# Turning a TensorE branch round and moving a cast from VectorE to ScalarE in a gated feed-forward

## The chip, the core and the metric

The kernel runs on one core of a Trainium2 chip. The metric is the device time in microseconds (us) of one execution; a median of several executions is given where there are several. The engines are named as in the profile: PE (TensorE matmuls), PEld (its weight loads), DVE (VectorE), ACT (ScalarE), POOL (GpSimd), SP (SyncE, which issues the loads and stores here).

## The reference, cut to what matters

A block of a transformer with modulation: a layer norm, linear attention with 16 heads, a residual, a second layer norm and a gated feed-forward with integer weights, and a second residual. `x` is 2 x 512 x 256, the hidden width is 704. The change lies in the last step:

```
gate = silu(qlinear(h, wq_gate, s_gate))        # h: 2 x 512 x 256, wq_gate: 704 x 256 integers
up   = qlinear(h, wq_up, s_up)
x    = x + gb * qlinear(gate * up, wq_down, s_down)
# qlinear(x, wq, scale) = x @ ((wq - 128) * scale[:, None]).T
```

## The kernel before

Each of the two batch rows b has 512 tokens. The hidden width is cut into 6 pieces m of 128 (the last has 64 real rows, and its gate and up parts share one matmul). To keep single precision out of fast matmuls, every operand is a sum of a high half (rounded to the matmul's format) and a low half (what the rounding lost), and a product is made of hi x hi, lo x hi and hi x lo. Integer weights are exact in their high half, unless some weight is too wide; a count of such weights is made on the device, and PE and VectorE branch on it. With the usual inputs the count is zero, so the usual path is `ffn(False)`; `ffn(True)` holds the extra work with the low halves of the weights.

The gated part of the kernel goes through b and m in order:

- PE (`hidden`, line 1024): gate(b, m) = 4 matmuls of 512 columns, then up(b, m) = 4 more, each into a PSUM bank of its own. Eight banks go round; before a bank is filled again, PE waits for the last reader of what was in it (`wait_free`).
- ScalarE (`silu_out`, line 537): silu of the gate bank into `silu_ring` (in the rows exp_ring), two slots.
- VectorE (`gate_up`, line 779): the product silu x up into `gu_ring` (in the rows inc_ring), two slots; line 783: a copy of it rounded to the matmul's format, the high half `gu_hi` (in the rows work); for m = 5 line 786 the low half too.
- GpSimd (`gate_up_low`, line 422): the low half, `gu_ring` less `gu_hi`, for m = 0 to 4.
- PE: down(b, t) for four token tiles t, 11 matmuls each that read all high and low halves of that b. Those of b = 0 stand behind hidden(1, 2) to hidden(1, 5) (line 871), those of b = 1 at the end (line 1062): first m = 0 to 4 of two tiles, 20 matmuls, then the other 24, all of which stand behind the low half for m = 5.
- VectorE (`output`, lines 792 and 795) scales the result and adds the residual for b = 1, GpSimd (line 428) adds it for b = 0, and SP stores.

Between these lies the second norm of b = 1: its statistics come from `out_project(1)` ahead of the branch; GpSimd makes `rstd` (line 400), VectorE `neg_mean` and half of the normalised rows (lines 624, 627) ahead of its first product, ScalarE the other half (line 505) behind its first silu. PE turns them after hidden(0, 2) (line 912); then ScalarE (`h_out`, lines 513 and 517), VectorE (`h_split`, lines 642, 646, 648) and GpSimd (`h_low`, line 415) make the high and low halves that hidden(1, 0) reads.

Every engine works through its own list in the order in which the code issues it. The branch of PE is

```
            with pe.If(wide > 0):
                ffn(True)
            with pe.Else():
                ffn(False)
```

Of the kernel before, what the change touches and what calls it, by code (L numbers as in the profile page):

```python
# [30 lines left out]
MC = -(-HID // P)  # L31
# [17 lines left out]
RING = 2  # L49
# [53 lines left out]
def adaln_block(nc, x, Wq, Wk, Wv, Wo, wq_gate, s_gate, wq_up, s_up, wq_down, s_down, c, wmod, out):  # L103
    F32, F32R, I32 = mybir.dt.float32, mybir.dt.float32r, mybir.dt.int32
    ACT, ALU, AX = mybir.ActivationFunctionType, mybir.AluOpType, mybir.AxisListType

    ctx = ExitStack()
    with ctx:
# [71 lines left out]
        silu_ring, gu_ring = exp_ring, inc_ring  # L180
# [17 lines left out]
        def rows(m):  # L198

            return slice(0, TAIL if m == MC - 1 else P)  # L200
# [81 lines left out]
        gu_ready = sem("gu_ready")  # L282
# [176 lines left out]
        def _(act):  # L459
# [41 lines left out]
            def normalise(norm, b):  # L501

                act.wait_ge(neg_mean_ready, norm * B + b)
                for n in range(b * NT + NT // 2, (b + 1) * NT):
                    act.activation(xn[:, n, :], x_tok[:, n, :], ACT.Identity, bias=neg_mean[:, n:n + 1],
                                   scale=rstd[:, n:n + 1]).then_inc(xn_ready[1], 1)
# [22 lines left out]
            def silu_out(b, m):  # L529
# [7 lines left out]
                last = act.activation(silu_ring[r, i % RING, :], ps("gate", b, m)[r, :], ACT.Silu, scale=sgT[r, m:m + 1])  # L537
                last.then_inc(silu_ready, 1)

            def ffn_out(j):  # L540
                hi_of(ffn_hi_ready, ffn_T(ffn_hi, j), "ffnT", j)

# [39 lines left out]
            for b in range(B):  # L582
                for m in range(MC):
                    silu_out(b, m)
                    if (b, m) == (0, 0):
                        normalise(1, 1)
                    if (b, m) == (0, H1_AT):
                        h_out(1, 1)

# [2 lines left out]
        def _(dve):  # L592
# [177 lines left out]
            def gate_up(b, m):  # L770
# [8 lines left out]
                last = dve.scalar_tensor_tensor(gu_ring[r, i % RING, :], up, suT[r, m:m + 1], silu_ring[r, i % RING, :],  # L779
                                                ALU.mult, ALU.mult)  # L780
                last.then_inc(gu_ready, 1)
                dve.wait_ge(gu_ready, i + 1)
                dve.tensor_copy(gu_hi[b][r, m, :], gu_ring[r, i % RING, :]).then_inc(gu_hi_ready, 1)  # L783
                if m == MC - 1:
                    dve.wait_ge(gu_hi_ready, i + 1)
                    dve.tensor_tensor(gu_hi[b][TAIL:P, m, :], gu_ring[r, i % RING, :], gu_hi[b][r, m, :].bitcast(F32),
# [66 lines left out]
            for b in range(B):  # L853
                for m in range(MC):
                    if (b, m) == (0, 0):
                        normalise(1, 1)
                    gate_up(b, m)
                    if (b, m) == (0, H1_AT):
                        h_split(1, 1)
                    if b == 1 and m >= MC - NT:  # L860
                        output(0, m - (MC - NT))
            for t in range(NT):
# [4 lines left out]
        def _(pe):  # L867
# [278 lines left out]
            for p in range(NT // 2):  # L1146
                out_project(1, p)
            pe.wait_ge(ffn_hi_ready, 2 * FW // PIECE)
            with pe.If(wide > 0):
                ffn(True)  # L1150
            with pe.Else():
                ffn(False)


# [20 lines left out]
```

## Time and profile before

| | |
|---|---|
| median of 3 runs | 93.41 us (93.14, 93.41, 95.14) |
| profiled execution, its own time | 92.76 us |
| its span, first to last instruction | 90.8 us |
| busy in the span: PE, PEld | 80.6 us (89%), 69.9 us (77%) |
| DVE, ACT, POOL | 70.3 us (77%), 47.9 us (53%), 36.2 us (40%) |

The span is what the trace's clock counts; 1.96 us of the profiled execution's time lie around it. Times in the rows are us from the start of the span. A busy share is a mean over stages that wait for different things, so what the change touches is read from the stretch from 54.5 us on.

### The profile page before, as it was taken

The numbers are of one execution on the slowest core, as the hardware profiler recorded it, in microseconds if no ns is written. First come the engines' busy times: TensorE is split into PE (matmuls) and PEld (weight loads), VectorE is DVE, ScalarE is ACT, GpSimd is POOL, SyncE is SP. The second block draws the span as 40 slices with busy tenths as digits, with TensorE's granted clock in tenths as the row PEclk, the third lists the DMA queues.
The fourth block names the chain that finished last, engine by engine and source line by source line (L and its number), as shares of the span: only waits on it lengthen the run. The fifth ranks groups of instructions, "written<-read, shape, count | busy, mean of one in ns | idle before, by whom it ended". The sixth has DMA issues, their size and how long they took to land.

```text
span 90.8 us, 1579 instructions
## 1 busy us (share of the span) xinstructions
PE 80.6 (89%) x545; PEld 69.9 (77%) x545; DVE 70.3 (77%) x167; ACT 47.9 (53%) x96; POOL 36.2 (40%) x47
## 2 busy tenths in 40 slices
PE   5947698999789999989999994999999999999960
PEld 5935566586478989969989893888888899899950
DVE  2357899969795375979999499499999999748680
ACT  1304493895867888993249994565633232320000
POOL 6021050928999000000004050456928168994300
PEclk9999999999999999999999999999999999999997
DMA  1899999990000000000000000000000000013142
GB/s 27 222 343 372 410 367 307 316 247 0 0 0 4 4 0 0 0 0 7 0 0 0 0 7 7 0 7 0 0 4 0 0 0 0 0 61 112 46 165 85
DMA packets 7945, 7.08 MB, mean 78 GB/s; under 512 B 2944, under 2 KB 6912, under 8 KB 7936
## 3 DMA queue, kind: packets, MB, share of 16 engines
q1 hardware_dynamic: 7392, 6.96, 24.4%
q8 instruction: 6, 0.10, 0.4%
q10 hardware_dynamic: 544, 0.00, 0.3%
q14 instruction: 3, 0.02, 0.1%
HBM read 5.91 MB, written 1.05 MB: 77 GB/s over the span
## 4 chain that ended last, share of the span: by engine, by line
PE 65%; DVE 13%; DMA 6%; ACT 5%; issue 5%; SPq 2%; POOL 1%; ACTq 0%
PE bank L871 25%; PE bank L1024 22%; PE bank L1062 6%; DMA wm<-in_L_wmod 6%; PE bank L881 4%; PE bank L912 3%; DVE act_lo L648 2%; ACT exp_ring L487 2%; DVE k_tok L696 2%; DVE stats L606 1%; PE bank L889 1%; DVE xn L727 1%; ACT inc_ring L488 1%; POOL rstd L400 1%; SPq L338 1%
## 5 line engine op out<-in xcount | busy, mean ns | idle before, releaser
L422 POOL TENSOR_TENSOR work<-inc_ring,work 128x512 fp32r<-128x512 f32 x10 | 13.0, 1300 | 8.0 <-DVE work L783 8.0
L537 ACT ACTIVATE exp_ring<-bank,sgT 128x512 f32<-128x512 f32 (+1 forms) x12 | 8.2, 685 | 14.9 <-PE bank L1024 10.8
L400 POOL TENSOR_TENSOR rstd<-var_eps,neg_half 128x4 f32<-128x4 f32 x4 | 4.1, 1016 | 27.2 <-DVE var_eps L615 27.2
L1024 PE MATMUL bank<-act_hi,ffn_hi 128*128 128x512 f32 x44 | 13.5, 396 | 1.3 <-issue 1.3
L1024 PE MATMUL bank<-act_lo,ffn_hi 128*128 128x512 f32 x44 | 13.3, 391 | 0.0
L779 DVE SCALAR_TENSOR_TENSOR inc_ring<-bank,suT,exp_ring 128x512 f32<-128x512 f32 (+1 forms) x12 | 9.0, 747 | 2.0 <-ACT exp_ring L537 1.3
L871 PE MATMUL bank<-work,act_hi 128*128 128x256 f32 (+1 forms) x48 | 10.4, 325 | 0.1
L1024 PEld LDWEIGHTS bank<-act_hi,ffn_hi 128*128 128x128 f32 x44 | 7.9, 188 | 2.9 <-issue 1.5
L415 POOL TENSOR_TENSOR act_lo<-h_full,act_hi 128x512 fp32r<-128x512 f32 x4 | 6.0, 1488 | 10.4 <-ACT h_full L517 10.4
L1024 PEld LDWEIGHTS bank<-act_lo,ffn_hi 128*128 128x128 f32 x44 | 8.3, 188 | 1.8
L783 DVE CAST work<-inc_ring 128x512 fp32r<-128x512 f32 (+1 forms) x12 | 8.2, 681 | 0.4
L487 ACT ACTIVATE exp_ring<-bank 128x256 f32<-128x256 f32 (+1 forms) x12 | 5.4, 453 | 5.3 <-PE bank L871 2.3
L871 PEld LDWEIGHTS bank<-work,act_hi 128*128 128x128 f32 x48 | 7.3, 190 | 1.1 <-issue 0.3
L606 DVE BATCH_NORM_STATS2 stats<-x_tok 128x6 f32<-128x256 f32 x16 | 5.9, 416 | 2.8 <-DMA x_tok<-in_L_attn_x 2.7
L407 POOL TENSOR_SCALAR work<-w_int 128x512 fp32r<-128x512 int32 x9 | 6.6, 749 | 0.7 <-DMA w_int<-in_L_ffn_wq_up 0.7
L696 DVE SCALAR_TENSOR_TENSOR k_tok<-exp_ring,inc_ring 128x256 f32<-128x256 f32 x8 | 5.0, 639 | 1.8 <-ACT inc_ring L488 1.7
L871 PEld LDWEIGHTS bank<-ffn_hi,work 128*128 128x128 f32 x44 | 5.8, 189 | 0.3
L871 PE MATMUL bank<-ffn_hi,work 128*128 128x256 f32 x44 | 5.9, 283 | 0.0
L477 ACT ACTIVATE ffn_hi<-bank 128x512 fp32r<-128x512 f32 x9 | 4.9, 615 | 1.6 <-PE bank L881 1.6
L871 PE MATMUL bank<-work,act_lo 128*128 128x256 f32 (+1 forms) x24 | 5.7, 318 | 0.0
L488 ACT ACTIVATE inc_ring<-bank 128x256 f32<-128x256 f32 (+1 forms) x12 | 5.4, 453 | 0.0
L1062 PE MATMUL bank<-ffn_hi,work 128*128 128x256 f32 x44 | 5.4, 283 | 0.0
(97 smaller groups left out, 169.7 us busy)
## 6 DMA issues: line engine op xcount, KB each, us to landing
x_tok<-in_L_attn_x SPq DMA_DIRECT2D x4, 256.0 KB, 4.5
wm<-in_L_wmod SPq DMA_DIRECT2D x1, 1024.0 KB, 7.8
out<-qT SPq DMA_DIRECT2D x8, 128.0 KB, 1.8
w_int<-in_L_ffn_wq_down SPq DMA_DIRECT2D x1, 704.0 KB, 9.1
w_int<-in_L_ffn_wq_gate SPq DMA_DIRECT2D x1, 640.0 KB, 9.6
w_int<-in_L_ffn_wq_up SPq DMA_DIRECT2D x1, 640.0 KB, 10.3
wm<-in_L_wmod SPq DMA_DIRECT2D x2, 256.0 KB, 5.0
w_nat<-in_L_attn_Wk SPq DMA_DIRECT2D x1, 256.0 KB, 4.4
```

Source lines behind the costliest of these rows:

```text
L407: pool.tensor_scalar(nat_blocks(ffn_nat, j), nat_blocks(w_int, j), -float(ZERO_POINT), 1.0, ALU.add, ALU.mult).then_inc(ffn_nat_ready, 1)
L422: pool.tensor_tensor(gu_lo[b][:, m, :], gu_ring[:, i % RING, :], gu_hi[b][:, m, :].bitcast(F32), ALU.subtract).then_inc(gu_lo_ready, 1)
L487: act.activation(exp_ring[:, i % RING, 0:width], src, ACT.Exp).then_inc(exp_ready, 1)
L488: return act.activation(inc_ring[:, i % RING, 0:width], src, ACT.Copy, bias=1.0).then_inc(inc_ready, 1)
L537: last = act.activation(silu_ring[r, i % RING, :], ps("gate", b, m)[r, :], ACT.Silu, scale=sgT[r, m:m + 1])
L606: dve.bn_stats(stats[:, n, :], x_tok[:, n, :]).then_inc(bn_done, 1)
L696: dve.scalar_tensor_tensor(to, exp_ring[:, i % RING, 0:width], 1.0, inc_ring[:, i % RING, 0:width], ALU.min, ALU.max).then_inc(phi_ready, 1)
L779: last = dve.scalar_tensor_tensor(gu_ring[r, i % RING, :], up, suT[r, m:m + 1], silu_ring[r, i % RING, :], ALU.mult, ALU.mult)
L783: dve.tensor_copy(gu_hi[b][r, m, :], gu_ring[r, i % RING, :]).then_inc(gu_hi_ready, 1)
L871: last = pe.matmul(dst, lhsT, rhs, start=i == 0, stop=i == len(pairs) - 1)
L1024: last = pe.matmul(ps(name, b, m)[:, :], up_weight(weight, names.index(name), k, m), act[:, k, tok], start=step is steps[0], stop=step is ...
L1062: last = pe.matmul(ps("down", 1, t)[:, 0:C], lhsT, rhs, start=m == 0 and i == 0, stop=m == MC - 1 and i == len(pairs) - 1)
```

## The change

Two things. PE's branch is written the other way round, so that the usual path stands right behind the compare and the other one behind it. And in the gated part, ScalarE makes the high half of silu x up, by an activation `Copy` behind the silu of the same (b, m); VectorE keeps the product, and the low half for m = 5, which comes behind `h_split(1, 1)` where both stand at one m. GpSimd's low halves stay where they were.

```
+            def gate_up_high(b, m):
+                r = rows(m)
+                act.wait_ge(gu_ready, b * MC + m + 1)
+                act.activation(gu_hi[b][r, m, :], gu_ring[r, (b * MC + m) % RING, :], ACT.Copy).then_inc(gu_hi_ready, 1)
...
                     silu_out(b, m)
                     if (b, m) == (0, 0):
                         normalise(1, 1)
+                    gate_up_high(b, m)
                     if (b, m) == (0, H1_AT):
                         h_out(1, 1)
...
                 last.then_inc(gu_ready, 1)
-                dve.wait_ge(gu_ready, i + 1)
-                dve.tensor_copy(gu_hi[b][r, m, :], gu_ring[r, i % RING, :]).then_inc(gu_hi_ready, 1)
+
+            def gate_up_low(b, m):
...
                     gate_up(b, m)
                     if (b, m) == (0, H1_AT):
                         h_split(1, 1)
+                    gate_up_low(b, m)
...
-            with pe.If(wide > 0):
+            with pe.If(wide < 1):
+                ffn(False)
+            with pe.Else():
                 ffn(True)
-            with pe.Else():
-                ffn(False)
```

ScalarE's list in the gated part, before (L537 silu, L505 half of the normalised rows, L513 and L517 h_out), from the table load ahead of the first silu on:

```order
L537 ACT_TABLE_LOAD
L537 ACTIVATE exp_ring<-bank,sgT 128x512
L505 ACTIVATE xn<-x_tok,neg_mean,rstd 128x256 x2
L537 ACTIVATE exp_ring<-bank,sgT 128x512 x2
L513 ACTIVATE act_hi<-bank,modT 128x512
L517 ACTIVATE h_full<-bank,modT 128x512
L537 ACTIVATE exp_ring<-bank,sgT 128x512 x2
```

The same place in the changed kernel, where L544 is the new copy from the ring to `gu_hi`:

```order
L537 ACT_TABLE_LOAD
L537 ACTIVATE exp_ring<-bank,sgT 128x512
L505 ACTIVATE xn<-x_tok,neg_mean,rstd 128x256 x2
L544 ACTIVATE work<-inc_ring 128x512
L537 ACTIVATE exp_ring<-bank,sgT 128x512
L544 ACTIVATE work<-inc_ring 128x512
L537 ACTIVATE exp_ring<-bank,sgT 128x512
L544 ACTIVATE work<-inc_ring 128x512
L513 ACTIVATE act_hi<-bank,modT 128x512
L517 ACTIVATE h_full<-bank,modT 128x512
L537 ACTIVATE exp_ring<-bank,sgT 128x512
```

Between every two silus there is now a copy that reads what VectorE made of the first of them.

VectorE's list from its first product on, before (L779 product, L783 high half, L642 to L648 h_split):

```order
L627 TENSOR_SCALAR xn<-x_tok,mean_var,rstd 128x256 x2
L779 SCALAR_TENSOR_TENSOR inc_ring<-bank,suT,exp_ring 128x512
L783 CAST work<-inc_ring 128x512
L779 SCALAR_TENSOR_TENSOR inc_ring<-bank,suT,exp_ring 128x512
L783 CAST work<-inc_ring 128x512
L779 SCALAR_TENSOR_TENSOR inc_ring<-bank,suT,exp_ring 128x512
L783 CAST work<-inc_ring 128x512
L642 TENSOR_SCALAR h_full<-bank,modT 128x512
```

And in the changed kernel (L786 product, L649 to L655 h_split, L796 the low half for m = 5):

```order
L634 TENSOR_SCALAR xn<-x_tok,mean_var,rstd 128x256 x2
L786 SCALAR_TENSOR_TENSOR inc_ring<-bank,suT,exp_ring 128x512 x3
L649 TENSOR_SCALAR h_full<-bank,modT 128x512
L653 CAST act_hi<-h_full 128x512
L655 TENSOR_TENSOR act_lo<-h_full,act_hi 128x512
L786 SCALAR_TENSOR_TENSOR inc_ring<-bank,suT,exp_ring 128x512 x2
L786 SCALAR_TENSOR_TENSOR inc_ring<-bank,suT,exp_ring 64x512
L796 TENSOR_TENSOR work<-inc_ring,work 64x512
```

All twelve casts L783 are gone from VectorE; the product now follows the product.

PE's list at the branch, before (L871 the last of out_project, L1002 the first of the path with low weights):

```order
L871 MATMUL bank<-work,act_hi 128x256 x2
L1149 COMPARE_AND_BRANCH
L1002 MATMUL bank<-ident_r,work 128x128 x36
L1024 MATMUL bank<-act_hi,ffn_hi 128x512 x4
```

In the changed kernel (L882 is out_project, L1035 `hidden`):

```order
L882 MATMUL bank<-work,act_hi 128x256 x2
L1160 COMPARE_AND_BRANCH
L1035 MATMUL bank<-act_hi,ffn_hi 128x512 x4
L1035 MATMUL bank<-act_lo,ffn_hi 128x512 x4
```

What runs with the usual inputs now stands right behind the compare, where before it stood behind the whole other path.

## Rows read from the trace of the kernel before

**Rows 1.** Busy time by stage of the gated part; columns on the second line.
```profile
core 0: us, PE busy (x) PEld busy (x) DVE busy (x) ACT busy (x) POOL busy (x), PEclk, DMA share, GB/s
53.20:53.60 0.40, 0.40 (x6) 0.40 (x6) 0.40 (x2) 0.40 (x2) 0.36 (x1) 1.00 0.15 41
...
62.47:72.56 10.09, 10.09 (x47) 8.27 (x46) 9.82 (x12) 4.76 (x7) 5.87 (x5) 1.00 0.00 1
```

**Rows 2.** The chain that ended last, from the branch: start us, us, what.
```profile
54.54 1.31 issue
...
87.72 0.44 DVE qT L792
```

**Rows 3.** Timeline of PE: start us, us, what, [idle before <-releaser].
```profile
66.90 1.08 PE L1024 MATMUL bank<-act_hi,ffn_hi 128*128 128x512 f32 x4
...
72.39 1.48 PE L871 MATMUL bank<-ffn_hi,work 128*128 128x256 f32 x11
...
82.25 5.44 PE L1062 MATMUL bank<-ffn_hi,work 128*128 128x256 f32 x44
```

**Rows 4.** Timeline of DVE, same columns.
```profile
51.54 0.81 DVE L642 TENSOR_SCALAR h_full<-bank,modT 128x512 f32<-128x512 f32 x1 [1.26 <-issue]
...
53.46 0.69 DVE L735 TENSOR_TENSOR x_tok<-bank,x_tok 128x512 f32<-128x512 f32 x1
...
58.75 0.75 DVE L779 SCALAR_TENSOR_TENSOR inc_ring<-bank,suT,exp_ring 128x512 f32<-128x512 f32 x1
...
63.20 0.80 DVE L642 TENSOR_SCALAR h_full<-bank,modT 128x512 f32<-128x512 f32 x1
...
64.98 1.67 DVE L648 TENSOR_TENSOR act_lo<-h_full,act_hi 128x512 fp32r<-128x512 f32 x1
66.57 0.74 DVE L779 SCALAR_TENSOR_TENSOR inc_ring<-bank,suT,exp_ring 128x512 f32<-128x512 f32 x1
...
81.91 0.75 DVE L779 SCALAR_TENSOR_TENSOR inc_ring<-bank,suT,exp_ring 64x512 f32<-64x512 f32 x1 [1.27 <-ACT exp_ring L537]
...
83.15 0.69 DVE L786 TENSOR_TENSOR work<-inc_ring,work 64x512 fp32r<-64x512 f32 x1
```

**Rows 5.** Timeline of ACT, in the gated part.
```profile
62.46 0.78 ACT L513 ACTIVATE act_hi<-bank,modT 128x512 fp32r<-128x512 f32 x1 [1.06 <-PE bank L912]
63.14 0.77 ACT L517 ACTIVATE h_full<-bank,modT 128x512 f32<-128x512 f32 x1
63.80 0.68 ACT L537 ACTIVATE exp_ring<-bank,sgT 128x512 f32<-128x512 f32 x1
...
67.40 0.68 ACT L537 ACTIVATE exp_ring<-bank,sgT 64x512 f32<-64x512 f32 x1 [1.45 <-DVE inc_ring L779]
...
81.14 0.68 ACT L537 ACTIVATE exp_ring<-bank,sgT 64x512 f32<-64x512 f32 x1 [2.46 <-PE bank L1024]
```

**Rows 6.** Timeline of ACT, earlier: copies and squares.
```profile
25.61 0.38 ACT L488 ACTIVATE inc_ring<-bank 128x256 f32<-128x256 f32 x1
...
34.38 0.59 ACT L488 ACTIVATE inc_ring<-bank 128x512 f32<-128x512 f32 x1
...
36.23 0.85 ACT L526 ACTIVATE squares<-work 128x768 bf16<-128x768 f32 x1
```

**Rows 7.** Timeline of POOL.
```profile
56.88 1.01 POOL L400 TENSOR_TENSOR rstd<-var_eps,neg_half 128x4 f32<-128x4 f32 x1 [2.18 <-DVE var_eps L615]
...
64.62 1.48 POOL L415 TENSOR_TENSOR act_lo<-h_full,act_hi 128x512 fp32r<-128x512 f32 x1
...
78.60 1.30 POOL L422 TENSOR_TENSOR work<-inc_ring,work 128x512 fp32r<-128x512 f32 x1
...
80.74 1.30 POOL L422 TENSOR_TENSOR work<-inc_ring,work 128x512 fp32r<-128x512 f32 x1
```

**Rows 8.** Groups of equal instructions: count, busy us, mean ns, idle before.
```profile
L779 DVE SCALAR_TENSOR_TENSOR inc_ring<-bank,suT,exp_ring 128x512 f32<-128x512 f32 x10 | 7.5, 746 | 0.7 <-PE bank L1024 0.5
...
L537 ACT ACTIVATE exp_ring<-bank,sgT 128x512 f32<-128x512 f32 x10 | 6.9, 686 | 11.0 <-PE bank L1024 8.4 <-DVE inc_ring L779 2.6
```

More of the change, by code:

```diff
@@ L781, in gate_up @@
                 last.then_inc(gu_ready, 1)
-                dve.wait_ge(gu_ready, i + 1)
-                dve.tensor_copy(gu_hi[b][r, m, :], gu_ring[r, i % RING, :]).then_inc(gu_hi_ready, 1)
+            def gate_up_low(b, m):
+                r = rows(m)
+                i = b * MC + m
                 if m == MC - 1:
```

## The prediction

> **What bounds the kernel now.** I read three views of the stretch from 54.5 us on. The chain that ended last goes through PE alone from the branch to VectorE's last two tiles; its one hole is 1.31 us of "issue" at 54.54, PE waiting for nothing but its own instructions [rows 2]. The busy times by stage then show PE full from 62.47 to 72.56 with VectorE close behind (9.82 of 10.09 us) and ScalarE at less than half (4.76) [rows 1]. The groups say what ScalarE does with the rest: its ten full silus sat idle for 11.0 us, 8.4 of them for PE [rows 8]. So PE is the bound, VectorE keeps up with little to spare, and ScalarE runs ahead: a silu needs only its gate bank and a ring slot freed two pieces back.
>
> **The branch.** What is removed is the hole. In 0.4 us from 53.20 the DMA engines moved 41 GB/s, some 16 KB, at a time when no load or store of the kernel is due [rows 1]; I read it as the code behind the jump, asked for while PE still had matmuls queued. With the usual path right behind the compare the hole lies between 0 and 1.31 us. I take 0.06, as nothing else shows a compare stopping PE: hidden(0, 0) at about 54.6, a gain of 1.25 us for PE. Whether it reaches the end is the next part's question. The new jump over the other path comes behind PE's last matmul. Its bounds are 0 and the 2.65 us from 53.20 to the first matmul behind the jump, and from PE's end (87.69) to the end of the span there are 3.1 us of VectorE's last tile and its store, so I cost it at nothing.
>
> **The cast.** Twelve casts leave VectorE, twelve copies go to ScalarE, where there is room by the sum of busy times. But ScalarE's list is now silu(m), copy(m), silu(m+1), copy(m+1), and copy(m) waits for the product that waits for silu(m). Queued behind the waiting copy is silu(m+1), whose gate bank has long been full, and for it waits the next product. So silu, product and copy of all pieces form one ring in which nothing overlaps. Its length, step by step:
>
> - silu 0.69, product 0.75 [rows 8];
> - silu to product: the silu at 81.14 ends at 81.82, the product starts at 81.91, 0.09 [rows 4, 5];
> - product to ScalarE: the product at 66.57 ends at 67.31, the silu that waited starts at 67.40, 0.09 [rows 4, 5];
> - the copy, 128x512 from SBUF, is not in this trace. Copies of that size from PSUM take 0.59, and 768 columns squared from SBUF 0.85; 256 columns more cost 0.59 - 0.38 = 0.21, so 0.85 - 0.21 = 0.64 [rows 6]. Bounds are 0.59 and a silu's 0.69; I take 0.64, the row that reads SBUF;
> - an activation starts 0.10 before the one ahead of it ends (62.46 + 0.78 against 63.14) [rows 5].
>
> Sum 0.69 + 0.09 + 0.75 + 0.09 + 0.64 - 0.10 = 2.16, say 2.15. PE needs for a piece some 1.83: from 66.90 to 72.39 it makes three [rows 3]. The ring is longer than PE's step, and PE cannot push it.
>
> The Trainium skill ("ScalarE: Activation LUTs", section "What ACT_TABLE_LOAD costs") gives an activation with immediate operands as 186 ns + 0.833 ns a column, by estimate 0.61 us for this copy. The ring would be 2.12 by it, and the end 0.4 us earlier than in the sum below.
>
> **Where the ring starts and ends.** The first product, at 58.75, does not stand on PE: VectorE makes the second norm's rows ahead of it, and these wait for rstd, which GpSimd ends at 57.89 [rows 4, 7] from sums taken ahead of the branch. So PE's earlier start moves it by nothing. From there to the last product, (1, 5), are 11 turns, and once h_out(1, 1) stands on ScalarE between copy and silu, 63.80 - 62.46 = 1.34 [rows 5]: 58.75 + 11 x 2.15 + 1.34 = 83.74, where before it was 81.91 [rows 4]. Then product 0.75, hand-over 0.09, copy 0.64, hand-over 0.09, low half 0.69: 86.00, against 83.84 before (83.15 + 0.69) [rows 4].
>
> PE's last 44 matmuls run from 82.25 to 87.69, 0.120 each with 0.15 for the last one's tail [rows 3]. The last 24 need this low half. Before, the first of these was due at 82.25 + 20 x 0.120 = 84.66, so the half was 0.8 us early; now it starts at 86.00 + 0.09. All behind it, VectorE's last tile and the store with it, moves by 86.09 - 84.66 = **1.43 us**.
>
> What hides the rest: GpSimd's low half for (1, 4), whose product stands a turn ahead of the last at 81.59, is ready at 81.59 + 0.75 + 0.09 + 0.64 + 0.09 + 1.30 = 84.46, and the 12 of the 20 early matmuls that stand behind it end at 86.0, just ahead of 86.09; GpSimd's own step there, 80.74 - 78.60 = 2.14 with a residual in between, just holds the ring's [rows 7]. PE's 1.25 us goes into waits: the first down needs the low half of (0, 5), by the same sum at 58.75 + 5 x 2.15 + 1.34 + 2.26 = 73.10, and PE would be there at 72.39 - 1.25 = 71.14 [rows 3], so it waits some 2 us. This is also why it would cost nothing if the hole stayed.
>
> **h_split, the term with two ends.** VectorE's part of the turn for (1, 1) follows product (0, 2) and precedes product (0, 3). The ring has room for it from 63.72 to 66.54 (58.75 + 3 x 2.15 + 1.34). Before the gated part it took 53.46 - 51.54 = 1.92; in it, beside GpSimd, 66.57 - 63.20 = 3.37, with 1.67 for the low half alone while GpSimd subtracted from 64.62 to 66.10 [rows 4, 7]. So it costs between 0 and 63.72 + 3.37 - 66.54 = 0.55. I take 0: GpSimd's subtraction of (0, 2) now starts at 64.6, behind VectorE's cast instead of ahead of it, which is nearer to the first row. The upper end stays in the range.
>
> The Trainium skill ("SBUF — State Buffer", section "Terms") says that VectorE and GpSimd share a pair of ports under an exclusive lock, and the loser waits out the other's whole instruction. The row agrees: the low half ended at 66.65, 0.55 behind GpSimd's end. It is the mechanism of the second rival below.
>
> **The sum.** 92.76 + 1.43 = 94.19 for the profiled execution, which lies 0.65 under the median of the runs; 93.41 + 1.43 = **94.84**. That is 1.5% slower. A difference under about 2% (1.87 us) is what a measurement of this kernel can hardly tell from none.
>
> **The rivals.**
> 1. PE stays the bound and the branch's gain comes through: 93.41 - 1.25 = 92.16. The last low half would have to be there 1.25 earlier than 84.66, which puts the last product at 81.07 and the ring at (81.07 - 58.75 - 1.34) / 11 = 1.91. For it speaks that the copy and the hand-overs of a waiting copy are in no row. Against it, silu and product alone make 1.44, and the three others would have to come to 0.47 instead of 0.72. With a ring of 2.02 the kernel is as fast as before.
> 2. Slower by over 2%: h_split is caught between two subtractions of GpSimd. If the one of (0, 2), 64.6 to 65.9, and then h_low, 65.96 to 67.44 (1.48), both go first, VectorE's low half ends 0.55 behind, at 67.99, and product (0, 3) starts at 67.9: 1.4 us behind the ring's 66.54. End at 94.84 + 1.4 = 96.2; caught by one alone, 0.55, at 95.4. It decides from 0.44 us of delay on. For it speaks the low half's 1.67 of before; against, that VectorE's cast is now first.
> 3. The change does not do what it says: the hole at the branch stays, because PE's queue runs dry at any compare. Price nothing, by the waits above: 94.8. A table load between silu and copy is excluded: the changed list has one, ahead of the first silu.
>
> **How the numbers follow.** The copy's bounds give 12 x 0.05 = 0.6 either way, so the forecast's own range is 94.2 to 95.4, with chance 0.55 (rival 3 in it, 0.05). Rival 2, up to 96.2: 0.22. Rival 1 at full, 92.2: 0.05. Between it and the forecast, a ring of 1.95 to 2.09: 0.18, with times of 92.6 to 94.2. The range that leaves 2 in 10 out goes from 93.2 to 96.2. Of the forecast some 0.08 lies above 95.28, of rival 2 nearly all: slower by over 2% 0.29; faster by over 2%, under 91.54, needs more than rival 1 gives: 0.03; within 2% 0.68.
>
> **What would show it.** Hole: the first 512-column matmul at 54.6 instead of 55.85. Ring: products from (0, 3) on 2.15 apart, VectorE idle before each with ScalarE's silu as releaser, silus no longer waiting for PE, copies waiting for the product. PE: a wait of about 2 us ahead of the first down, for VectorE's low half. End: that of (1, 5) at about 86.0, in the chain with ScalarE and VectorE in turn where PE stood. The forecast is wrong if products come 1.9 apart or closer (the ring overlaps), if the first product is not at 58.75, or if product (0, 3) lags behind its silu (h_split).

## The result and the profile after

The changed kernel takes 97.18 us, the median of four executions (96.73 to 97.35), against 93.64 us (four executions of the kernel before, 93.14 to 95.14). The ratio is 1.0389, with a 95% interval of 1.032 to 1.0457: slower by 3.9%. Forecast were 94.84 us and a range of 93.2 to 96.2. Some executions of any of these kernels are disturbed and some per cent longer; medians take them in, the ratios here and below leave them out, so that the two need not agree.

The profiled execution took 97.35 us, its span is 95.4. That is 4.59 us more than the profiled execution before, and it lies in two places: VectorE's last tile ends at 90.78 instead of 88.60 (+2.18), and from there to the end of the span it takes 4.6 us instead of 2.2 (+2.4).

Timeline of PE, the rows that answer to [rows 2, 3]:

```profile
54.57 1.08 PE L1035 MATMUL bank<-act_hi,ffn_hi 128*128 128x512 f32 x4
...
67.95 1.19 PE L1035 MATMUL bank<-act_lo,ffn_hi 128*128 128x512 f32 x4 [0.96 <-DVE act_lo L655]
...
74.36 1.55 PE L882 MATMUL bank<-ffn_hi,work 128*128 128x256 f32 x11 [1.56 <-DVE work L796]
...
84.37 5.49 PE L1073 MATMUL bank<-ffn_hi,work 128*128 128x256 f32 x44
```

The hole at the branch is gone: the first 512-column matmul starts at 54.57, right behind `out_project`. In its place stand two waits for VectorE, at 67.95 for the low half of the second norm and at 74.36 for the low half of (0, 5), ahead of the first down.

The chain that ended last, which answers to [rows 2], runs through ScalarE and VectorE up to that first down, and from there through PE alone to VectorE's last tile:

```profile
73.41 0.70 DVE work L796
74.11 0.25 issue
74.36 1.55 PE bank L882 x11
...
84.53 5.34 PE bank L1073 x44
89.88 0.02 issue
89.90 0.43 DVE qT L802
```

Timeline of VectorE in the gated part, the rows that answer to [rows 4]:

```profile
58.95 0.74 DVE L786 SCALAR_TENSOR_TENSOR inc_ring<-bank,suT,exp_ring 128x512 f32<-128x512 f32 x1
61.04 0.75 DVE L786 SCALAR_TENSOR_TENSOR inc_ring<-bank,suT,exp_ring 128x512 f32<-128x512 f32 x1 [1.35 <-ACT exp_ring L537]
63.13 0.75 DVE L786 SCALAR_TENSOR_TENSOR inc_ring<-bank,suT,exp_ring 128x512 f32<-128x512 f32 x1 [1.33 <-ACT exp_ring L537]
63.79 0.80 DVE L649 TENSOR_SCALAR h_full<-bank,modT 128x512 f32<-128x512 f32 x1
64.63 1.57 DVE L653 CAST act_hi<-h_full 128x512 fp32r<-128x512 f32 x1
66.24 1.66 DVE L655 TENSOR_TENSOR act_lo<-h_full,act_hi 128x512 fp32r<-128x512 f32 x1
67.82 0.74 DVE L786 SCALAR_TENSOR_TENSOR inc_ring<-bank,suT,exp_ring 128x512 f32<-128x512 f32 x1
...
84.54 0.75 DVE L786 SCALAR_TENSOR_TENSOR inc_ring<-bank,suT,exp_ring 64x512 f32<-64x512 f32 x1 [0.99 <-ACT exp_ring L537]
85.99 0.69 DVE L796 TENSOR_TENSOR work<-inc_ring,work 64x512 fp32r<-64x512 f32 x1 [0.70 <-ACT work L544]
...
90.36 0.42 DVE L805 TENSOR_TENSOR qT<-qT,x_tok 128x256 f32<-128x256 f32 x1
```

Products now come 2.09 apart (58.95, 61.04, 63.13), and later (84.54 - 67.82) / 8 = 2.09, with VectorE idle for 1.33 in most turns, for 1.00 where an output tile stands between the products, because of ScalarE. Between them stands `h_split`, whose cast took 1.57 and whose subtraction took 1.66. GpSimd's timeline shows what it ran beside them, the first from 0.01 us ahead of the cast:

```profile
64.62 1.30 POOL L422 TENSOR_TENSOR work<-inc_ring,work 128x512 fp32r<-128x512 f32 x1 [0.78 <-ACT work L544]
65.95 1.39 POOL L415 TENSOR_TENSOR act_lo<-h_full,act_hi 128x512 fp32r<-128x512 f32 x1
```

Timeline of ScalarE, two turns of the ring (L544 the new copy, L537 silu), which answer to [rows 5]:

```profile
74.92 0.63 ACT L544 ACTIVATE work<-inc_ring 128x512 fp32r<-128x512 f32 x1 [0.96 <-DVE inc_ring L786]
75.45 0.67 ACT L537 ACTIVATE exp_ring<-bank,sgT 128x512 f32<-128x512 f32 x1
77.00 0.63 ACT L544 ACTIVATE work<-inc_ring 128x512 fp32r<-128x512 f32 x1 [0.87 <-DVE inc_ring L786]
77.53 0.67 ACT L537 ACTIVATE exp_ring<-bank,sgT 128x512 f32<-128x512 f32 x1
```

The copies wait for the product, the silus wait for nothing but the copy ahead of them. The groups say the same over the whole run, beside [rows 8]:

```profile
L786 DVE SCALAR_TENSOR_TENSOR inc_ring<-bank,suT,exp_ring 128x512 f32<-128x512 f32 (+1 forms) x12 | 9.0, 750 | 11.0 <-ACT exp_ring L537 9.7
...
L544 ACT ACTIVATE work<-inc_ring 128x512 fp32r<-128x512 f32 (+1 forms) x12 | 7.6, 632 | 11.2 <-DVE inc_ring L786 11.2
...
L537 ACT ACTIVATE exp_ring<-bank,sgT 128x512 f32<-128x512 f32 (+1 forms) x12 | 8.1, 672 | 0.7 <-PE bank L1035 0.7
```

ScalarE's wait for PE, 8.4 us before, is 0.7; VectorE's wait for PE is gone, and each of the two waits 11 us, mostly for the other.

The tail, as busy time of the engines in short stretches (the last figures are the DMA engines' share and GB/s):

```profile
core 0: us, PE busy (x) PEld busy (x) DVE busy (x) ACT busy (x) POOL busy (x), PEclk, DMA share, GB/s
...
92.74:93.84 1.10, 0.00 (x0) 0.00 (x0) 0.00 (x0) 0.00 (x0) 0.00 (x0) 1.00 0.06 15
93.84:94.54 0.70, 0.00 (x0) 0.00 (x0) 0.00 (x0) 0.00 (x0) 0.00 (x0) 0.85 0.07 12
```

All engines are done, and yet the end waits. In 1.10 us from 92.74 one DMA engine of sixteen (share 0.06) moves 15 x 1.10 = 16.5 KB: one piece of 16 KB in the trace's instruction queue, code, from 92.83 to 93.86. Right behind it, in 0.70 us, come 12 x 0.70 = 8.4 KB at the share of one engine: the last 9 of the 144 packets of the last store, whose other 135 were through at 92.74. The rows do not name a packet's engine; that these nine, a sixteenth of the store, waited behind the code is read from their number and from their start at 93.84.

It is the store that the end waits for, and not PE's own way to its end: in all fourteen traces of this case the span ends 0.78 to 0.85 us behind the store's last packet, and in four of them PE's last code fetch runs past that end (with the later jump, below, to 95.11, where the span ends at 93.74).

The code was fetched in two pieces, and both count. The first, from 88.55 to 89.87, came beside a store that SP issued at 88.35; this issue took 1.89 us instead of 0.33, so that the last three stores went out bunched, from 90.28 on. The 135 packets of the last store were through 92.74 - 90.78 = 1.96 us behind VectorE's last tile, where the whole store takes 1.38 without a fetch (kernel before: 89.98 - 88.60). So of the 2.4 us some 0.6 came ahead of the second fetch and 94.54 - 92.74 = 1.80 with it.

### The profile page after: what moved, and what is told of

The parts are those of the page before. It is cut to its first block and busy times, and to the rows that moved or that the text cites. A ratio compares the mean times of both kernels' runs of the same rounds, so it can differ in the third digit from the quotient of the medians.

```text
span 95.4 us, 1580 instructions
## 1 busy us (share of the span) xinstructions
PE 82.0 (86%) x545; PEld 70.3 (74%) x545; DVE 63.2 (66%) x155; ACT 54.5 (57%) x108; POOL 35.9 (38%) x47
## 3 DMA queue, kind: packets, MB, share of 16 engines
HBM read 5.91 MB, written 1.05 MB: 73 GB/s over the span
## 5 line engine op out<-in xcount | busy, mean ns | idle before, releaser
L786 DVE SCALAR_TENSOR_TENSOR inc_ring<-bank,suT,exp_ring 128x512 f32<-128x512 f32 (+1 forms) x12 | 9.0, 750 | 11.0 <-ACT exp_ring L537 9.7
L1035 PE MATMUL bank<-act_lo,ffn_hi 128*128 128x512 f32 x44 | 13.5, 395 | 1.0 <-DVE act_lo L655 1.0
L544 ACT ACTIVATE work<-inc_ring 128x512 fp32r<-128x512 f32 (+1 forms) x12 | 7.6, 632 | 11.2 <-DVE inc_ring L786 11.2
L1035 PE MATMUL bank<-act_hi,ffn_hi 128*128 128x512 f32 x44 | 13.8, 400 | 0.0
L1035 PEld LDWEIGHTS bank<-act_lo,ffn_hi 128*128 128x128 f32 x44 | 8.2, 188 | 3.2 <-DVE act_lo L655 1.4
L882 PE MATMUL bank<-work,act_hi 128*128 128x256 f32 (+1 forms) x48 | 10.4, 324 | 0.1
L1035 PEld LDWEIGHTS bank<-act_hi,ffn_hi 128*128 128x128 f32 x44 | 7.9, 189 | 1.9 <-ACT h_full L517 0.4
L537 ACT ACTIVATE exp_ring<-bank,sgT 128x512 f32<-128x512 f32 (+1 forms) x12 | 8.1, 672 | 0.7 <-PE bank L1035 0.7
L882 PEld LDWEIGHTS bank<-work,act_hi 128*128 128x128 f32 x48 | 7.3, 189 | 1.1 <-issue 0.3
L882 PEld LDWEIGHTS bank<-ffn_hi,work 128*128 128x128 f32 x44 | 5.7, 191 | 2.2 <-issue 2.0
L882 PE MATMUL bank<-ffn_hi,work 128*128 128x256 f32 x44 | 6.0, 285 | 1.6 <-DVE work L796 1.6
L1080 PE MATMUL bank<-ones 128*128 128x128 f32 x24 | 5.1, 404 | 1.1 <-DVE ones L600 1.1
L1080 PEld LDWEIGHTS bank<-ones 128*128 128x128 f32 x24 | 4.9, 314 | 1.1 <-DVE ones L600 1.1
L882 PE MATMUL bank<-work,act_lo 128*128 128x256 f32 (+1 forms) x24 | 5.7, 318 | 0.0
```

Source lines behind the costliest of these rows:

```text
L544: act.activation(gu_hi[b][r, m, :], gu_ring[r, (b * MC + m) % RING, :], ACT.Copy).then_inc(gu_hi_ready, 1)
L882: last = pe.matmul(dst, lhsT, rhs, start=i == 0, stop=i == len(pairs) - 1)
L1035: last = pe.matmul(ps(name, b, m)[:, :], up_weight(weight, names.index(name), k, m), act[:, k, tok], start=step is steps[0], stop=step is ...
L1080: last = pe.matmul(ps("warm", 0)[:, 0:P], ones[:], ones[:], start=True, stop=True)
```

## The experiments

A "tail" is the time from the end of VectorE's last tile to the end of the span: 2.2 before, 4.6 in the changed kernel. My theory after the result: the whole loss is (a) the ring of silu, product and copy with `h_split` caught in it, and (b) PE's new jump over the other path, whose code fetch holds up the last store; the branch's gain is real but covered by (a). Rivals: the cast alone explains everything and the jump is harmless; or the jump has a fixed price wherever it stands.

### The turned branch alone

```
-            with pe.If(wide > 0):
-                ffn(True)
-            with pe.Else():
-                ffn(False)
+            with pe.If(wide < 1):
+                ffn(False)
+            with pe.Else():
+                ffn(True)
```

> The kernel before with PE's branch turned round and nothing else; VectorE keeps its casts. In the changed kernel 4.6 us lie between the end of VectorE's last tile (90.78) and the end of the span (95.4), against 2.2 before. Theory A (the new jump over the other path, at the end of PE's list, fetches code from memory, and this fetch holds up the last stores): the first 512-column matmul comes 1.25 us earlier, VectorE's last tile ends 0.8 to 1.25 earlier, at 87.4 to 87.8, but the tail is 4.6 instead of 2.2: span 92.0 to 92.4, ratio to the kernel before 1.013 to 1.018. Rival B (the tail is long because the ring makes the last tiles come late and close together; the jump costs nothing, as predicted): tail 2.2, span 89.6 to 90.0, ratio 0.987 to 0.991.

Measured: 93.97 us (92.87, 93.15, 94.79, 95.67) against 93.56; the executions spread too far for a ratio. In the profiled one, at 92.87, VectorE ends at 88.53, where 87.4 to 87.8 was expected and 88.60 is the kernel before. PE's timeline shows where the 1.25 us went:

```profile
66.76 1.21 PE L1024 MATMUL bank<-act_lo,ffn_hi 128*128 128x512 f32 x4 [0.29 <-DVE act_lo L648]
...
72.15 1.55 PE L871 MATMUL bank<-ffn_hi,work 128*128 128x256 f32 x11 [0.53 <-DVE work L786]
```

The busy time of the engines in this stretch (PE, PEld, DVE, ACT, POOL):

```profile
58.80:72.10 13.30, 12.53 (x58) 9.74 (x56) 12.88 (x18) 6.49 (x11) 8.00 (x6) 1.00 0.00 1
```

PE waits for VectorE, which is busy for 12.88 of 13.30 us. At 72.15 PE is only 0.24 ahead of its 72.39 before [rows 3]. VectorE is a second bound beside PE, and the branch alone is worth nothing that shows (its two shortest executions, 92.87 and 93.15, lie among those of the kernel before). The tail was 2.4 here: in this execution the same jump did next to no harm. That had to be explained. In its trace the second fetch starts at 90.12, as the store's last packet is through (90.13).

### The cast alone

The `+` and `-` lines of the change except those of the branch.

> The changed kernel with PE's branch as it was before: only the cast is moved to ScalarE. Theory A: the ring is the same, as it does not start at PE, so VectorE's last tile ends at 90.8 as in the changed kernel, and the tail is 2.2: span 93.0, ratio 1.024 (the changed kernel: 1.039). Rival B: the tail goes with the ring, 4.6: span 95.4, ratio 1.05.

Measured: 96.87 us (95.67 to 97.22), ratio 1.0294, interval 1.0183 to 1.0404. The cast alone makes the kernel slower, and the interval, which rests on two executions (95.67 and 96.55), holds the expected 1.024. Only the longest, 97.22, was traced. Its last row of VectorE:

```profile
92.57 0.42 DVE L805 TENSOR_TENSOR qT<-qT,x_tok 128x256 f32<-128x256 f32 x1
```

VectorE ends at 92.99, not at the expected 90.8, since its first product came at 61.07 behind a hole of 2.10 us. But the tail is 95.17 - 92.99 = 2.2: the ring without the new jump does not lengthen it. What the hole adds to the ring, which rival 3 priced at nothing, these runs don't settle: the interval overlaps with that of the next kernel, which has the cast, no hole and no jump (1.0098 to 1.0234).

### The changed kernel without the other path

```
             with pe.If(wide < 1):
                 ffn(False)
-            with pe.Else():
-                ffn(True)
```

It leaves out what PE would do for weights that are too wide; the usual inputs have none.

> The changed kernel without the other path on PE: the part that is left out is the work with low halves of too wide weights, which does not run with these inputs. The jump at the end of PE's list then goes nowhere far. Theory A: VectorE's last tile ends at 90.8 as in the changed kernel, the tail is 2.2: span 93.0, ratio 1.024. Rival B: nothing changes, span 95.4, ratio 1.039.

Measured: 94.93 us (94.81 to 94.98), ratio 1.0166, interval 1.0098 to 1.0234. VectorE's last row and the DMA engines in the tail:

```profile
90.33 0.43 DVE L805 TENSOR_TENSOR qT<-qT,x_tok 128x256 f32<-128x256 f32 x1
```

```profile
91.00:92.20 1.20, 0.00 (x0) 0.00 (x0) 0.00 (x0) 0.00 (x0) 0.00 (x0) 1.00 0.37 123
92.20:92.90 0.70, 0.00 (x0) 0.00 (x0) 0.00 (x0) 0.00 (x0) 0.00 (x0) 1.00 0.00 0
```

VectorE ends at 90.76 as in the changed kernel (90.78), and the tail is 2.2: no code is fetched there (the last fetch starts at 75.98), and the store runs through. With nothing to jump over, 97.18 - 94.93 = 2.25 us are back. So the loss has two parts, and the rival by which the cast explains all is out.

### GpSimd's low half moved behind `h_low`

```
 (GpSimd, gated part, for (b, m) = (0, 2))
-    gate_up_low(b, m)
     h_low(1, 1)
+    gate_up_low(b, m)
```

> The changed kernel with GpSimd's list in another order at one place: its low half of (0, 2) stands behind its part of the second norm instead of ahead of it. In the changed kernel product (0, 3) starts at 67.82, 1.27 behind the ring's turn, because VectorE's cast (1.57 us) and low half (1.66) of the second norm run beside two subtractions of GpSimd. If that is contention with the first of these, GpSimd is idle from 63.9 to 65.9, VectorE's cast takes 0.43 and its low half 0.69, product (0, 3) starts at 66.6 and all behind it comes 1.2 us earlier: VectorE's last tile ends at 89.6, span 94.2, ratio 1.026. If VectorE's two steps are slow for another reason, the time stays at ratio 1.039.

Measured: 96.63 us (94.27 to 97.85), too spread for a ratio. VectorE's timeline of the profiled execution (96.18 us):

```profile
64.79 0.43 DVE L653 CAST act_hi<-h_full 128x512 fp32r<-128x512 f32 x1
65.25 0.69 DVE L655 TENSOR_TENSOR act_lo<-h_full,act_hi 128x512 fp32r<-128x512 f32 x1
66.70 0.75 DVE L786 SCALAR_TENSOR_TENSOR inc_ring<-bank,suT,exp_ring 128x512 f32<-128x512 f32 x1 [0.76 <-ACT exp_ring L537]
69.25 0.75 DVE L786 SCALAR_TENSOR_TENSOR inc_ring<-bank,suT,exp_ring 128x512 f32<-128x512 f32 x1 [1.79 <-ACT exp_ring L537]
```

With GpSimd idle beside them the same cast takes 0.43 and the same subtraction 0.69, and product (0, 3) waits for its silu, not for `h_split`. So the 1.57 and 1.66 were GpSimd's doing. Half of the gain is lost again one turn on: product (0, 4) comes 2.55 behind. Probably this is because GpSimd now holds the ring's slot of (0, 2) longer, until 68.67; the row names the silu, which ended at 68.70, and the two were not separated. VectorE ends at 90.20, 0.58 earlier instead of the 1.2 expected.

The span is 94.2 as expected, but by luck: VectorE's end came 0.6 later than expected, and the tail is 4.0 instead of 4.6. In this tail, too, the second fetch (91.04 to 92.69) comes ahead of the last nine packets of the last store: 135 are through at 91.58, the nine follow from 92.67 to 93.37, 1.79 later.

### The silu of the next piece ahead of the copy

The cast on ScalarE, the branch as before; up to tile (1, 2) ScalarE makes silu(m + 1) before copy(m), so that silu, product and copy are no longer one ring.

```
                     silu_out(b, m)
...
-                    gate_up_high(b, m)
+                    i = b * MC + m
+                    if 0 < i <= SILU_AHEAD:          # SILU_AHEAD = 8
+                        gate_up_high(*divmod(i - 1, MC))
+                    if i >= SILU_AHEAD:
+                        gate_up_high(b, m)
```

> The run with the cast alone moved (branch as before), with one change on ScalarE: up to (1, 2) silu(m+1) is issued ahead of copy(m); from there on copy follows its own silu. Nothing else moves: the same twelve copies on ScalarE, the same products. Theory (the cost of the moved cast is the order silu, copy, silu, a ring in which the next silu waits for this piece's product): the ring is cut, products come at PE's step of 1.83 or closer, VectorE's last tile ends as in the kernel before at 88.6, or a little earlier; ratio 0.99 to 1.005, against 1.029 with the ring. Rival (the cost is that the copies load ScalarE, 0.63 us each, whatever their place): VectorE's last tile at 90.5 or later, ratio 1.02 or more.

Measured: 93.51 us (93.28 to 93.93), ratio 0.9999, interval 0.9961 to 1.0036; VectorE's last tile ends at 89.16 in the profiled execution, 0.56 later than expected. The order of two instructions on ScalarE is worth the whole of what the cast cost (2.9%, by its interval 1.8 to 4.0). `h_split` is not caught either (its cast 0.43, its subtraction 0.69): the copy of (0, 2) now stands behind a silu more, and GpSimd's subtraction of it starts at 65.55, when `h_split` is done.

### Matmuls ahead of the branch

Three kernels try to cover the hole of the kernel before instead of turning the branch: the first six matmuls of hidden(0, 0) stand ahead of the compare (the low-weight path's scratch bank is moved for that), once in the kernel before and once with the silus ahead; and, in the second of these, only the first four.

```
+            hidden(0, 0, False, 0)       # the first six (or four) matmuls
             with pe.If(wide > 0):
                 ffn(True)                # hidden(0, 0) from there on
```

> The kernel before (cast on VectorE, branch as before), with the first six matmuls of hidden(0, 0), which both paths need, ahead of PE's branch (the scratch bank of the other path moves to another bank). PE then has 1.37 us of queued work while it fetches the code behind the jump, so the hole of 1.31 us is covered without a far jump at the end. With branch alone turned, PE started 1.3 us earlier and the end did not move, since VectorE was busy from 58.8 to 72 and PE waited for it at the first down. If that reading holds: hole under 0.3, VectorE's last tile at 88.3 to 88.6, ratio 0.99 to 1.0. If PE alone is the bound: VectorE's last tile at 87.4, ratio 0.987.

> Both of these: the cast on ScalarE with silus ahead, and six matmuls ahead of the branch. If VectorE was the second bound beside PE, taking the twelve casts (some 8 us) from it without a ring lets the covered hole come through: no wait of PE at the first down, VectorE's last tile at 87.2 to 87.6, tail 2.2, span 89.5, ratio 0.985 to 0.99. If a third thing binds (GpSimd's step of 2.14 us in the last pieces, or the second norm's rows that end at 58.75), VectorE's last tile stays at 88 or later, ratio 0.995 or more.

> The kernel before with the cast on ScalarE and silus ahead, the branch as before, and only the four matmuls of hidden(0,0) on ffn_hi x the high weights, which need no low half, ahead of PE's branch. If the hole stayed in the two runs with six matmuls ahead because the sixth waited for the low half of ffn, so that the compare came late: the compare is reached before 53.0, the idle time at the branch falls from 1.1 to 1.5 to about 0.5, VectorE's end is at 88.0 to 88.3, ratio 0.988 to 0.993. If the branch's price comes whole wherever it stands: idle time over 1.0 again, ratio 0.997.

Measured: 93.34 us, ratio 0.9971 (0.9935 to 1.0008); 93.29 us, ratio 0.9971 (0.9935 to 1.0006); 93.64 us, ratio 0.9979 (0.9953 to 1.0005). All three missed what they were made for. PE's timeline with four ahead:

```profile
54.90 1.09 PE L1048 MATMUL bank<-act_hi,ffn_hi 128*128 128x512 f32 x4
57.53 1.19 PE L1048 MATMUL bank<-act_lo,ffn_hi 128*128 128x512 f32 x4 [1.54 <-issue]
```

The hole stands behind the matmuls put ahead, 1.54 with four, 1.47 and 1.10 with six, against 1.31 [rows 2]. My reason for the second try, that the sixth matmul waited for the low half, is wrong, since the four wait for none. The window of this kernel with the code fetch, as [rows 1] have theirs from 53.20 on:

```profile
55.06:55.46 0.40, 0.40 (x3) 0.31 (x3) 0.40 (x2) 0.40 (x1) 0.00 (x0) 1.00 0.16 41
```

A window books a whole transfer where it starts: these 16 KB took 1.05 us from 55.06, and those of the kernel before 0.94 us from 53.34, not 0.40. PE then had 54.54 - 53.34 = 1.20 us of queued work left before, 54.90 + 1.09 - 55.06 = 0.93 with four matmuls more ahead, and 1.30 and 1.29 with six, while the first matmul behind the branch came 2.51 us, 2.47, 2.76 and 2.39 behind the start of the fetch. The compare is reached only so far ahead of the matmuls that run; what is put ahead of it also puts it off. Four or six matmuls cover nothing, and the price is paid at each place.

### Both causes taken away

The changed kernel without the other path and with the silus ahead (again without what PE would do for weights that are too wide).

> The run without the other path on PE (left out: the work with low halves of too wide weights), with silus ahead of copies on ScalarE up to (1, 2). This is the changed kernel without its ring and without its far jump. Theory: ring and jump were the whole loss, so what is left is the gain of the branch: products no longer 2.08 apart, VectorE's last tile at 87.2 to 87.6, tail 2.2, span 89.6, ratio 0.985 to 0.99 (with the ring it was 1.017). Rival (something else in the changed kernel costs too): ratio 1.0 or more.

Measured: 91.91 us (91.78 to 92.2), ratio 0.9829, interval 0.9797 to 0.9862. The tail is 2.2, and VectorE's last row is

```profile
87.32 0.42 DVE L810 TENSOR_TENSOR qT<-qT,x_tok 128x256 f32<-128x256 f32 x1
```

So ring and jump are the whole loss, and with both away the branch's gain comes through: 88.60 - 87.74 = 0.86 of the 1.25, which neither the turned branch alone nor the cast alone, with the silus ahead (0.9999), could give.

### The changed kernel with the silus ahead, the other path kept

> The changed kernel, other path kept behind PE's jump, but ScalarE's silu of the next tile ahead of its copy of this tile up to tile (1,2), so that the ring is cut. If ring and jump are the whole loss and the jump's price is fixed: VectorE's end at about 87.7 (the run without the other path had 87.75), then a tail 2.3 longer than 2.2, the median about 1.02 x 91.9 / 93.6, that is 94.1 us, ratio 1.005. If the price depends on what is in flight when the code is fetched (the fetch that follows the jump comes some 4.2 us after it, PE's part now ends near 85.5, so that the fetch would start near 89.8, as the last store's packets go): tail 2.2 to 2.6, about 92.1 us, ratio 0.985. A rival in which the ring was not what e2's loss came from gives 95.5 or more.

Measured: 92.26, 92.46 and 92.53 us in three executions, 93.94, 94.1 and 94.97 in the other three; the ratio of the first three is 0.9845, interval 0.9778 to 0.9912. These beat both kernels, and it computes all that they compute. The one at 92.53 was traced; what the jump costs in the three longer ones is not shown. VectorE's last row, and the stretches of [rows 1] and of the tail:

```profile
87.58 0.42 DVE L810 TENSOR_TENSOR qT<-qT,x_tok 128x256 f32<-128x256 f32 x1
```

```profile
62.47:72.56 10.09, 9.85 (x47) 7.91 (x46) 6.72 (x10) 6.76 (x13) 6.52 (x6) 1.00 0.01 2
88.00:89.70 1.70, 0.00 (x0) 0.00 (x0) 0.00 (x1) 0.00 (x0) 0.00 (x0) 1.00 0.76 246
89.70:90.50 0.80, 0.00 (x0) 0.00 (x0) 0.00 (x0) 0.00 (x0) 0.00 (x0) 1.00 0.00 0
```

The jump is there and in this execution costs nearly nothing: tail 2.5. The second code fetch starts at 89.70, as the store's last packets are through. In the stretch VectorE is down from 9.82 to 6.72, and PE, at 9.85, is alone near full.

### The last stores from another queue

In the changed kernel ScalarE, idle by then, issues the four stores of b = 1 instead of SP.

```
+            for t in range(NT):              # at the end of ScalarE's list
+                act.wait_ge(y_ready[1], t + 1)
+                act.dma_start(out_dram[1][:, t, :], y[:, NT + t, :]).then_inc(out_stored, 16)
```

> The changed kernel, the four stores of b = 1 issued by ScalarE instead of SP. If the code fetch after PE's jump holds up a DMA engine that carries a sixteenth of each store: the last packets still come right behind the second fetch, tail 3.5 to 4.6, ratio 1.03 to 1.04. If only SP's queue, or the descriptors that SP writes, is held up: tail 2.2 to 2.5, ratio 1.015 to 1.02. VectorE's end stays at 90.7 in both.

Measured: 95.31 us (95.13 to 96.54), ratio 1.0197, interval 1.0113 to 1.0282; VectorE ends at 91.04, tail 2.3. That is what the second answer, SP's queue, gives. But the tail does not settle it: in this execution the second fetch started at 92.62, 0.07 behind the store's last packet, so it had nothing to hold up.

The first fetch settles it. It ran from 89.53 to 90.45, and nine packets of one of SP's earlier stores came only behind it, until 91.17. ScalarE's first two stores, in a queue of their own, had 135 packets each through at 89.94 and 90.67; their other nine each came only from 91.17 on, when SP's nine were through. Packets of both queues stood behind the code, a sixteenth of each store, so what is held up is a DMA engine that both queues use, and not SP's queue.

### A later jump

The changed kernel with ten matmuls more, into a bank nobody reads, behind PE's last one: they change nothing but when PE jumps.

```
+                    pe.wait_ge(*last_read("up", 1, MC - 2))
+                    for _ in range(IDLE_MATMULS):         # 10, at the end of ffn(False)
+                        pe.matmul(bank[i][:, 0:C], gu_hi[1][:, 0, 0:P], down_weight(ffn_hi, 0), start=True, stop=True)
```

> The changed kernel with ten more matmuls of 256 columns behind PE's last one, into a bank that nobody reads any more; ScalarE, VectorE, GpSimd and SP as in the changed kernel. They put PE's jump off by some 1.2 us (0.12 each) and change nothing ahead of it. If the jump costs because the second code fetch, 4.2 us behind the first, meets the last store: the fetch now starts near 94.0, the last store's packets are in by 92.8, VectorE's end stays at 90.8, tail 2.2 to 2.8 instead of 4.6, median 95.3 to 95.9, ratio 1.017 to 1.024: more work, and 1.5 us faster. If the jump's price is a fixed length behind PE's end: the tail stays 4.6 or grows by up to 1.2, median 97.2 to 98.4, ratio 1.038 to 1.05.

Measured: 95.56 us (95.53 to 95.81), ratio 1.0202, interval 1.0142 to 1.0261. PE, VectorE's last row and the tail:

```profile
89.70 1.36 PE L1083 MATMUL bank<-ffn_hi,work 128*128 128x256 f32 x10
```

```profile
90.36 0.42 DVE L806 TENSOR_TENSOR qT<-qT,x_tok 128x256 f32<-128x256 f32 x1
```

```profile
92.92:93.69 0.77, 0.00 (x0) 0.00 (x0) 0.00 (x0) 0.00 (x0) 0.00 (x0) 1.00 0.00 0
```

VectorE ends at 90.78, to the hundredth as in the changed kernel, PE works 1.2 us longer, and the kernel is 97.18 - 95.56 = 1.6 us faster. The store's last packet is through at 92.92 and the second fetch starts at 93.69. This is the cause shown: the jump costs by what is in flight when its code fetches come, and not a fixed length. The other traces agree: in the two with the second fetch ahead of the last packets (the changed kernel and GpSimd's order) the tail is 4.6 and 4.0, in the four with it as they end or behind them 2.3 to 3.0.

The tail here is 2.96, above the expected 2.2 to 2.8. The first fetch, from 89.83 to 91.51, now stands beside the last stores: the last packet comes 92.92 - 90.78 = 2.14 behind VectorE's end instead of 1.38. This is about what the kernel still loses against the one without the other path (95.56 and 94.93).

## Why the prediction was wrong, step by step

One term above all made the miss: the jump, put at nothing, cost 2.25 us. A second term put at nothing, `h_split`, cost 1.26, and a shorter ring made up 0.78 of it. And the end was not reached by the path that was forecast.

**The hole: right.** 1.31 to nothing, the first matmul at 54.57 where 54.6 was said. All eight traced kernels with the branch turned have no hole, the six with the branch as before have 1.10 to 2.10. The row that the code fetch was read from was weaker evidence than it seemed: the changed kernel has a 16 KB fetch at this place too, from 53.01, and no hole behind it.

**The start of the ring: right.** The first product at 58.95 where 58.75 was said; the whole kernel up to there ran 0.2 later in this execution (`out_project` from 51.76 instead of 51.55).

**The ring: right in kind, and close.** 2.09 for a turn where 2.15 was said; the copy 0.63 for 0.64. Over 11 turns that is 0.66 less than forecast. The estimate from the Trainium skill ("ScalarE: Activation LUTs", section "What ACT_TABLE_LOAD costs") was 0.61 for the copy, 0.02 under the measured, and 2.12 for the ring, between forecast and measurement.

**h_split: wrong, "I take 0".** Product (0, 3) came at 67.82 where the ring would have had it at 63.13 + 2.09 + 1.34 = 66.56: 1.26 late. It was the mechanism of rival 2, caught between two subtractions, at the 1.4 priced there less 0.14. The row taken as nearest, 1.92, was the wrong one: it has no GpSimd beside the cast. What I argued, that VectorE's cast now comes first, did not hold. In the kernel before the cast stands 64.03 - 63.20 = 0.83 behind the start of `h_split`:

```profile
64.03 0.91 DVE L646 CAST act_hi<-h_full 128x512 fp32r<-128x512 f32 x1
```

So the forecast had it at 63.72 + 0.83 = 64.55, only 0.05 ahead of GpSimd's 64.6; in the run GpSimd started at 64.62 and the cast at 64.63, and it was the cast that waited (1.57, against 0.43 with GpSimd moved away). The rule of the Trainium skill's "SBUF — State Buffer" (section "Terms"), that the loser of the shared ports waits out the other's whole instruction, agrees with these four numbers: VectorE's cast ended 0.28 behind GpSimd's first subtraction (66.20 and 65.92), its subtraction 0.56 behind the second (67.90 and 67.34).

**The end: wrong path.** The forecast had PE wait at the end for the last low half. That half came at 86.68 where 86.00 was said; 0.2 + 1.26 - 0.66 (11 turns) - 0.12 (the steps behind the last product) = 0.68. But PE did not wait for it: it wanted the half at 84.37 + 20 x 0.120 = 86.77. PE had lost the time already at its first down, at 74.36 where 73.2 follows from the forecast, and ran without a gap from there, as the chain that ended last shows. Here the two paths lie 0.09 us apart, which is luck, and VectorE's end moved by 2.18 where 1.43 was said.

**The jump: wrong, "I cost it at nothing".** It cost 2.25 us by the medians and 2.4 in the profile, some 0.6 with its first fetch and 1.8 with its second. The bounds were there, 0 and 2.65, and so was the cover, 3.1 us of VectorE's last tile and its store. What failed is the cover: I set PE's wait against it as if the fetch took only PE's time. But the fetch is a transfer, and so is the store that was to hide it. The Trainium skill ("Runtime: NRT & Kernel Launch", section "Instruction fetch mechanics") says that a taken branch to code outside the window at hand forces a transfer of the target's code; the trace agrees, with 16 KB from 88.55 on at the jump and none there without the other path. By the Trainium skill ("DMA: Bandwidth & Descriptors", section "Queues, rings and completion order") a DMA engine turns between its queues by whole packets; the nine packets behind 16 KB agree with that.

**Adding up.** 94.19 forecast for the profiled execution, + 0.2 later start, + 1.26 `h_split`, - 0.66 - 0.12 for the ring, + 2.4 jump = 97.27; it took 97.35. Without the jump the kernel is at 94.93, next to the forecast of 94.84, but by luck and not for the forecast's reasons: the ring's error and `h_split`'s stand against each other, and the profiled execution of before was 0.9 under its median.

**The bound.** "PE is the bound, VectorE keeps up with little to spare" was read from 9.82 of 10.09 us [rows 1] and taken too lightly: the turned branch alone gained nothing because VectorE held PE back by 0.29 and 0.53. The two parts of the change need each other, and a part of rival 1's 1.25 us was in reach (VectorE's end 0.86 and 0.6 earlier, ratios 0.9829 and 0.9845, in the two kernels with the branch turned and the silus ahead), though not with the copies in the order in which they stood.

## What to carry to other kernels

When work moves to an idle engine, write its list down in order and look for an instruction that waits for the very engine it is meant to relieve, with that engine's next input queued behind it: here one swap, silu of the next piece ahead of the copy of this one, was worth 3.3% (0.9829 / 1.0166, the two kernels without the other path). A code fetch is a transfer: a jump at the end cannot be counted as hidden by a store that shares a DMA engine with it, and what it costs depends on which of the two comes first (tails of 2.3 to 4.6 us with the same jump). Where two engines are both nearly full, freeing either alone may show nothing, as here; try the two together before dropping one.

## What the runs showed of the hardware that was not expected

- A code fetch of 16 KB took 0.9 to 1.7 us and held back one engine's part of a store, 9 of 144 packets, until it was through (93.86 in the changed kernel, with the last packet at 94.54). With stores in SP's and in ScalarE's queue, nine packets of a store in each queue waited behind the same fetch.
- PE's jump over the other path brought two fetches of 16 KB, 3.1 to 4.3 us apart (89.53 and 92.62 with the stores on ScalarE, 88.55 and 92.83 in the changed kernel). Ten matmuls without use that put it off by 1.2 us made the kernel 1.6 us faster. In fourteen traces the span ended 0.78 to 0.85 us behind the store's last packet, in four of them while the second fetch was still running.
- Matmuls placed ahead of PE's compare did not cover its code fetch: the hole behind it was 1.10 to 1.54 us with four or six of them, 1.31 with none.
- VectorE's cast of 128x512 took 1.57 us beside a GpSimd subtraction that started 0.01 us ahead of it, and 0.43 us without. Where VectorE's subtraction came first, at 64.30 against 64.38 in the kernel with the silus ahead and the other path kept, it took 0.69 us and GpSimd's 1.78 instead of 1.30.
